# Layer 0's routed experts, over all tokens or over lists of the chosen tokens

### Which function is being tuned?

```python
def _L0_ffn_ref(x, router_w, router_b, w1, b1, w2, b2):
    B, S, HID, DFF, E, K = (4, 256, 128, 512, 8, 256)
    b, s, h = x.shape
    xf = x.reshape(-1, h)
    logits = xf @ router_w + router_b
    scores = jax.nn.softmax(logits, axis=-1)
    G, idx = jax.lax.top_k(scores.T, K)
    toks = xf[idx]
    h1 = jax.nn.relu(jnp.einsum('ekh,ehf->ekf', toks, w1) + b1[:, None, :])
    eo = jnp.einsum('ekf,efh->ekh', h1, w2) + b2[:, None, :]
    contrib = (eo * G[..., None]).reshape(-1, h)
    y = jnp.zeros_like(xf).at[idx.reshape(-1)].add(contrib)
    return y.reshape(b, s, h)
...
xn = _layernorm(x, axis=-1)
s = _L0_attn_ref(xn, ...)
g = _silu(_L0_ffn_ref(xn, ...))
x = x + s * g
```

### What was edited?

Layer 0's experts no longer run over all tokens. A new phase, `slot_lists_phase`, comes directly behind the choice. It ranks each expert's chosen tokens (a running count by two matmuls and a shift-and-add over the 32 tiles), splits the rank into two digits of 16, and multiplies one-hot forms of the digits by token number and by score in 32 accumulating matmuls; the two lists (2048 token numbers, 2048 scores) go through DRAM to get one slot to a partition. Then `chosen_experts_phase` gathers each expert's 2 x 128 rows of the normed tokens by indirect DMA, runs the expert on 256 columns, and adds the weighted results to `gated_sum` in DRAM by indirect DMA with addition; the two scatters of an expert start when those of the expert before have landed. A copy of the normed tokens goes to DRAM and `gated_sum` is zeroed while the linear attention runs; the weights of all 8 experts are loaded during the choice; the sums come back into SBUF by a load issued in the MLP's phase. `gate_bias_phase` and the call of `expert_phase` over 8 experts are gone.

```diff
--- before.py
+++ after.py
@@ -780,7 +780,7 @@
                                 add_down(b)
 
 
-def mix_phase(nc, phase, m):
+def mix_phase(nc, phase, m, g_loaded):
 
     with Scope(nc, phase) as s:
         sg = s.sb("sg", [P, 2, 512])
@@ -790,6 +790,7 @@
 
         @block.scalar
         def _(act):
+            act.wait_ge(g_loaded, 16)
             with act.Fori(0, NB // 2) as i:
                 for k in range(2):
                     n = i * 2 + k
@@ -915,7 +916,7 @@
             act.activation(rows[:, :], ps[0:12 * 6, 0:P], ACT.Copy).then_inc(kept, 1)
 
 
-def expert_choice_phase(nc, phase, m, n_experts, capacity):
+def expert_choice_phase(nc, phase, m, n_experts, capacity, mark, ahead):
 
 
 
@@ -925,7 +926,6 @@
     TRIED = 3
     with Scope(nc, phase) as s:
         score = s.sb("score", [P, NT, E])
-        mark = s.sb("mark", [P, NT, E])
         marks = s.sb("marks", [P, TRIED, NT, E])
         equal = s.sb("equal", [P, NT, E])
         within = s.sb("within", [P, NT, E])
@@ -946,6 +946,11 @@
         over = lambda x: x.unsqueeze(1).to_broadcast([P, NT, E])
         flat = lambda x: x[:, :, :].rearrange("p t e -> p (t e)")
 
+        @block.sync
+        def _(sp):
+            for to, of, sem in ahead:
+                sp.dma_start(to, of).then_inc(sem, 16)
         @block.scalar
         def _(act):
             act.wait_ge(exp_in, 1)
@@ -1009,6 +1014,204 @@
             link(dve.tensor_tensor(within[:, :, :], within[:, :, :], equal[:, :, :], ALU.mult))
             link(dve.tensor_tensor(mark[:, :, :], mark[:, :, :], within[:, :, :], ALU.add))
             link(dve.tensor_tensor(m.GATE[:, :, 0:E], mark[:, :, :], score[:, :, :], ALU.mult))
+def slot_lists_phase(nc, phase, m, mark, n_experts, token_of, share_of):
+    E = n_experts
+    N, CHUNKS = 16, 4
+    PER = NT // CHUNKS
+    with Scope(nc, phase) as s:
+        total = s.sb("total", [P, NT, E])
+        sums = [s.sb(f"sums{k}", [P, NT, E]) for k in range(2)]
+        rank = s.sb("rank", [P, NT, E])
+        whole, high_i, low_i = (s.sb(x, [P, NT, E], I32) for x in ("whole", "high_i", "low_i"))
+        high, low = s.sb("high", [P, NT, E]), s.sb("low", [P, NT, E])
+        token_i, token = s.sb("token_i", [P, NT], I32), s.sb("token", [P, NT])
+        block_i, block = s.sb("block_i", [P, E, N], I32), s.sb("block", [P, 2, E, N])
+        is_high, is_low = s.sb("is_high", [P, NT, E, N]), s.sb("is_low", [P, NT, E, N])
+        named = s.sb("named", [P, NT, 2, E, N])
+        own = s.sb("own", [P, 2, E, N])
+        lists = s.sb("lists", [P, 2, N])
+        by_tile = s.sb("by_tile", [2 * N, P])
+        prefix, totals, summed, turned = (s.banks(x, 1)[0] for x in ("prefix", "totals", "summed", "turned"))
+        step, counted, numbered, one_hot, token_named, share_named, summed_ready, lists_ready, stored, loaded, turned_ready = map(
+            s.sem, ("step", "counted", "numbered", "one_hot", "token_named", "share_named", "summed_ready", "lists_ready", "stored", "loaded", "turned_ready"))
+        blk = s.enter_context(nc.Block())
+        flat = lambda x: x[:, :, :].rearrange("p t e -> p (t e)")
+        MOST = NT * P // SLOTS
+        tiles = lambda c: slice(c * PER, (c + 1) * PER)
+        count = m.place[:, MOST:MOST + N].unsqueeze(1).to_broadcast([P, PER * E, N])
+        rows = lambda x, c: x[:, tiles(c), :, :].rearrange("p t e n -> p (t e) n")
+        wide = lambda x, c: x[:, tiles(c), :].rearrange("p t e -> p (t e)").unsqueeze(2).to_broadcast([P, PER * E, N])
+        @blk.tensor
+        def _(pe):
+            pe.matmul(totals[:, 0:NT * E], m.ones[:, :], flat(mark), start=True, stop=True).then_inc(counted, 1)
+            pe.matmul(prefix[:, 0:NT * E], m.before[:, :], flat(mark), start=True, stop=True).then_inc(counted, 1)
+            for c in range(CHUNKS):
+                pe.wait_ge(share_named, c + 1)
+                pe.wait_ge(token_named, c + 1)
+                for t in range(c * PER, (c + 1) * PER):
+                    last = pe.matmul(summed[:, 0:2 * E * N], is_high[:, t, :, :].rearrange("p e n -> p (e n)"), named[:, t, :, :, :].rearrange("p k e n -> p (k e n)"),
+                                     start=(t == 0), stop=(t == NT - 1))
+            last.then_inc(summed_ready, 1)
+            pe.wait_ge(loaded, 16)
+            pe.transpose(turned[:, 0:2 * N], by_tile[:, :], m.ident[0:2 * N, 0:2 * N]).then_inc(turned_ready, 1)
+        @blk.gpsimd
+        def _(pool):
+            pool.iota(token_i[:, :], pattern=[[P, NT]], base=0, channel_multiplier=1).then_inc(numbered, 1)
+            pool.iota(block_i[:, :, :], pattern=[[-N, E], [0, N]], base=0, channel_multiplier=1).then_inc(numbered, 1)
+            for c in range(CHUNKS):
+                pool.wait_ge(one_hot, c + 2)
+                pool.tensor_tensor(named[:, tiles(c), 0, :, :].rearrange("p t e n -> p t (e n)"), is_low[:, tiles(c), :, :].rearrange("p t e n -> p t (e n)"),
+                                   token[:, tiles(c)].unsqueeze(2).to_broadcast([P, PER, E * N]), ALU.mult).then_inc(token_named, 1)
+        @blk.sync
+        def _(sp):
+            sp.wait_ge(lists_ready, 1)
+            sp.dma_start(m.lists.rearrange("k (p n) -> p k n", n=N), lists[:, :, :]).then_inc(stored, 16)
+            sp.wait_ge(stored, 16)
+            sp.dma_start(by_tile[:, :], m.lists.rearrange("k (i p) -> (k i) p", p=P)).then_inc(loaded, 16)
+        @blk.vector
+        def _(dve):
+            link = chained(dve, step)
+            dve.wait_ge(numbered, 2)
+            dve.tensor_copy(token[:, :], token_i[:, :]).then_inc(one_hot, 1)
+            link(dve.tensor_copy(block[:, 0, :, :], block_i[:, :, :]))
+            link(dve.tensor_scalar(block[:, 1, :, :], block[:, 0, :, :], float(N), None, ALU.is_lt))
+            link(dve.tensor_scalar(block[:, 0, :, :], block[:, 0, :, :], 0.0, None, ALU.is_ge))
+            link(dve.tensor_tensor(block[:, 0, :, :], block[:, 0, :, :], block[:, 1, :, :], ALU.mult))
+            link(dve.tensor_copy(block[:, 1, :, :], block[:, 0, :, :]))
+            dve.wait_ge(counted, 1)
+            link(dve.tensor_copy(flat(total), totals[:, 0:NT * E]))
+            link(dve.memset(sums[0][:, 0:1, :], 0.0))
+            link(dve.tensor_copy(sums[0][:, 1:, :], total[:, 0:NT - 1, :]))
+            for n, shift in enumerate((1, 2, 4, 8, 16)):
+                x, y = sums[n % 2], sums[(n + 1) % 2]
+                link(dve.tensor_tensor(y[:, shift:, :], x[:, shift:, :], x[:, 0:NT - shift, :], ALU.add))
+                link(dve.tensor_copy(y[:, 0:shift, :], x[:, 0:shift, :]))
+            dve.wait_ge(counted, 2)
+            link(dve.tensor_tensor(flat(rank), prefix[:, 0:NT * E], flat(sums[1]), ALU.add))
+            link(dve.scalar_tensor_tensor(out=rank[:, :, :], in0=rank[:, :, :], scalar=1.0, in1=mark[:, :, :], op0=ALU.add, op1=ALU.mult))
+            link(dve.tensor_scalar(rank[:, :, :], rank[:, :, :], -1.0, None, ALU.add))
+            link(dve.tensor_copy(whole[:, :, :], rank[:, :, :]))
+            link(dve.tensor_single_scalar(high_i[:, :, :], whole[:, :, :], 4, ALU.logical_shift_right))
+            link(dve.tensor_single_scalar(low_i[:, :, :], whole[:, :, :], N - 1, ALU.bitwise_and))
+            link(dve.tensor_copy(high[:, :, :], high_i[:, :, :]))
+            link(dve.tensor_copy(low[:, :, :], low_i[:, :, :]))
+            for c in range(CHUNKS):
+                dve.tensor_tensor(rows(is_low, c), wide(low, c), count, ALU.is_equal).then_inc(one_hot, 1)
+                link(dve.tensor_tensor(rows(is_high, c), wide(high, c), count, ALU.is_equal))
+                dve.tensor_tensor(named[:, tiles(c), 1, :, :], is_low[:, tiles(c), :, :], m.GATE[:, tiles(c), 0:E].unsqueeze(3).to_broadcast([P, PER, E, N]),
+                                  ALU.mult).then_inc(share_named, 1)
+            dve.wait_ge(summed_ready, 1)
+            link(dve.tensor_tensor(own[:, :, :, :].rearrange("p k e n -> p (k e n)"), summed[:, 0:2 * E * N], block[:, :, :, :].rearrange("p k e n -> p (k e n)"), ALU.mult))
+            dve.tensor_reduce(lists[:, :, :], own[:, :, :, :].rearrange("p k e n -> p k n e"), AX, ALU.add).then_inc(lists_ready, 1)
+            dve.wait_ge(turned_ready, 1)
+            dve.tensor_copy(token_of[:, :], turned[:, 0:N])
+            dve.tensor_copy(share_of[:, :], turned[:, N:2 * N])
+def chosen_experts_phase(nc, phase, m, n_experts, nf, token_of, share_of, w, bias, w_loaded):
+    E = n_experts
+    HALF = nf * P
+    with Scope(nc, phase) as s:
+        rows = s.sb("rows", [P, 2 * E, P])
+        xt = s.sb("xt", [P, 2, 2 * P])
+        h = s.sb("h", [P, 2, nf, 2 * P])
+        y = s.sb("y", [P, 4, P])
+        turned = s.banks("turned", 2)
+        up = [s.banks(f"up{k}_", 2) for k in range(2)]
+        down = s.banks("down", 2)
+        gathered = [s.sem(f"gathered{i}") for i in range(2 * E)]
+        turned_ready, xt_ready, up_ready, h_ready, down_ready, biased, y_ready, added = map(
```

(99 more changed lines are left out.)

### What did one profiled run look like?

One profiled execution on the slowest core, in us unless ns is written; L12 is line 12 of the kernel. 1 busy time (PEld: TensorE's weight loads), 2 busy tenths in 40 slices (PEclk: granted clock), 3 DMA queues, 4 the chain that ended last, 5 costly groups with the idle time before them and its releaser, 6 DMA issues. The chain is left out here.

```text
span 4385.3 us, 69311 instructions
## 1 busy us (share of the span) xinstructions
PE 3106.6 (71%) x23097; PEld 1956.3 (45%) x23097; DVE 2242.6 (51%) x4981; ACT 1383.8 (32%) x2575; POOL 996.9 (23%) x999
## 2 busy tenths in 40 slices
PE   6999616999943506792467399999883546599894
PEld 3555514677731405341134244444452335477563
DVE  4555573111147391698442766666225378411565
ACT  4444202333324000001233245555442332243332
POOL 0000000000000462200323055555241664000131
PEclk9999857999966557896689599999995778599997
DMA  5000000000000112000022200000121100002112
GB/s 189 1 1 0 1 4 5 15 10 10 5 0 3 40 38 39 1 0 0 4 66 59 50 9 9 9 9 9 50 59 48 38 2 1 11 16 109 28 46 75
DMA packets 132526, 116.90 MB, mean 27 GB/s; under 512 B 54874, under 2 KB 111929, under 8 KB 131564
## 3 DMA queue, kind: packets, MB, share of 16 engines
q1 hardware_dynamic: 119244, 88.84, 7.1%
q0 software_dynamic: 13088, 25.60, 1.8%
HBM read 67.62 MB, written 48.39 MB: 26 GB/s over the span
## 5 line engine op out<-in xcount | busy, mean ns | idle before, releaser
L2325 DVE CUSTOM_DVE_ANT_0 decayed_sd<-decayed_ring,decayed_decay 128x512 f32<-128x512 f32 x512 | 332.0, 688 | 184.2 <-PE decayed_ring L2182 184.2
L441 POOL DMA_INDIRECT rows_out<-experts_y,experts_tok x217 | 211.9, 976 | 651.0 <-DVE experts_y L535 447.5
L2307 ACT ACTIVATE decayed_pt<-decayed_ring 128x512 f32<-128x512 f32 x512 | 278.1, 595 | 242.3 <-PE decayed_ring L2202 242.3
L690 PEld LDWEIGHTS experts_down<-experts_w,experts_h 128*128 128x128 f32 x2048 | 263.9, 192 | 107.3 <-issue 103.7
L2182 PE MATMUL decayed_ring<-decayed_k,decayed_q_own 32*128 32x512 f32 x1024 | 289.6, 668 | 2.9 <-ACT decayed_k L2286 2.9
L758 DVE SCALAR_TENSOR_TENSOR L0c_G<-experts_down,all_gate,L0c_G 128x128 f32 x256 | 85.6, 351 | 371.4 <-PE experts_down L690 370.4
L724 ACT ACTIVATE experts_h<-experts_up,experts_w 128x512 f32<-128x512 f32 x256 | 175.9, 687 | 281.3 <-PE experts_up L679 279.9
L690 PE MATMUL experts_down<-experts_w,experts_h 128*128 128x128 f32 x2048 | 264.7, 275 | 0.0
L679 PE MATMUL experts_up<-all_XNT,experts_w 128*128 x512 | 259.0, 598 | 5.4 <-DMA experts_w<-in_L_experts 5.4
L1720 PE MATMUL fir_ps<-fir_padded,fir_diag 128*128 128x512 f32 x480 | 209.2, 598 | 25.0 <-POOL fir_diag L1694 25.0
L2129 POOL TENSOR_TENSOR decayed_near<-decayed_sd,decayed_top 128x512 f32<-128x512 f32 x128 | 133.7, 1045 | 273.7 <-DVE decayed_top L2325 273.7
(11 more groups left out here) (516 smaller groups left out, 6944.2 us busy)
## 6 DMA issues: line engine op xcount, KB each, us to landing
rows_in<-linear_zero SPq DMA_DIRECT2D x55, 264.0 KB, 3.9
experts_tok<-rows_in SPq DMA_DIRECT2D x217, 66.0 KB, 1.8
L3w_w<-in_L_experts SPq DMA_DIRECT2D x1, 6912.0 KB, 20.6
L3w_up_bias<-bias_rows SPq DMA_DIRECT2D x1, 4608.0 KB, 31.1
experts_w<-in_L_experts SPq DMA_DIRECT2D x8, 514.0 KB, 3.5
L1c_rows<-rows_out SPq DMA_DIRECT2D x16, 256.0 KB, 5.3
L2c_rows<-rows_out SPq DMA_DIRECT2D x16, 256.0 KB, 5.2
L3c_rows<-rows_out SPq DMA_DIRECT2D x16, 256.0 KB, 5.1
```

The costliest lines, as they stand in the source:

```text
L441: pool.indirect_dma_start(m.rows_out, bass.IndirectOffsetOnAxis(tok[:, q, P:P + 1].bitcast(U32), 0), y[:, q, :], None, bounds_check=2 * NT ...
L690: last = pe.matmul(down[b % 2][:, t * P:(t + 1) * P], h[:, b % 2, f, t * P:(t + 1) * P], w2, start=(f == 0 and t == 0), stop=(f == nf - 1) ...
L2307: act.activation(pt[:, y % 2, i, :], bank("far", 4 * y + i)[:, :], ACT.Exp).then_inc(exp_ready, 1)
L2325: dve.tensor_tensor_reduce(out=sd[:, x % 2, g, :], in0=bank("score", 4 * x + g)[:, :], in1=decay[:, qt, :], scale=1.0, scalar=-3.0e38, op0 ...
```

### What were the times without the change?

| | before |
|---|---|
| median of 3 runs (lowest to highest) | 4383.38 us (4374.59 to 4384.84) |
| the profiled execution, its time | 4387.07 us |
| its span | 4385.3 us |
| TensorE (PE) busy | 3106.6 us, 71% of the span |
| VectorE (DVE) busy | 2242.6 us, 51% |
| ScalarE (ACT) busy | 1383.8 us, 32% |
| GpSimd (POOL) busy | 996.9 us, 23% |
| mean bandwidth of the DMA engines | 27 GB/s |

### What happened to the run time?

The kernel now needs 8.5% less time.

| | before | after |
|---|---|---|
| median, 4 runs each (lowest to highest) | 4382.93 us (4374.59 to 4384.84) | 4007.73 us (4003.11 to 4011.59) |
| the profiled execution: span | 4385.3 us | 4003.6 us |
| TensorE busy | 3106.6 us | 2690.6 us |
| VectorE busy | 2242.6 us | 2183.5 us |
| GpSimd busy | 996.9 us | 1040.7 us |

The ratio after to before is 0.9147, with a 95% interval of 0.9131 to 0.9163: the kernel is 8.5% faster, by 375 us in the medians and by 381.7 us between the two profiled executions.

What follows compares the result with a forecast made beforehand. It took TensorE to bound the dense experts and the scatter chain the listed ones. 4383 - 484 + 40 (lists) + 80 (listed experts) + 3 (transfers) = 4022 us; it predicted 4025 us, 8 times in 10 between 3988 and 4070.

Steps and rivals of the forecast that it cites:

- What was removed: Layer 0's dense experts and bias phase: 455 us of experts plus most of 31 us ahead, some 484 us, all on the path.
- The lists at 40 us: New list phase ahead of the MLP: on the path, its operations, passes, matmuls, DRAM transfers and borders together about 40 us.
- The chained small operations: In the lists: about 25 chained VectorE operations of the size of the 420 ns one, 10 us.
- The twelve passes over 1024 elements: In the lists: twelve passes, some 1.2 us each, 14 us; GpSimd's products beside them, 10 us hidden.
- The tail of matmuls and the mask: At the lists' end: last matmuls, block mask and reduction, 6 us.
- the round trip through DRAM: In the lists: a store and a load of small pieces, 1.8 us or more each, with their issue 6 us.
- The listed experts at 80 us: The listed experts' phase: bound by scatters rather than TensorE, about 80 us with gathers, start and end.
- a chain of scatters: Listed experts: two issues of about 1 us, landing and the addition's reading, 6 to 8 us an expert, 56 for eight.
- The gathers: Listed experts: 16 gathers on GpSimd ahead of the scatters, 16 us.
- Start and end: Listed experts' phase: its start and end, included in the about 80 us beside scatters and gathers.
- TensorE's clock: Listed experts: 28 us of TensorE at full clock, near 57 at the 0.50 that stretches with gaps show.
- The hidden transfers at 3 us: Token store, zeros, weights and load of the sums: under other phases, given 3 us.

### Why was the prediction right, and which terms were off?

**The cause.** The change makes the kernel 375 us faster (4382.93 to 4007.73 us, ratio 0.9147, interval 0.9131 to 0.9163) because layer 0's experts no longer run over rows that the choice throws away: 2048 rows in place of 32768. With 4 of the 8 dense experts alone left in the kernel before, its time fell by 227 us and TensorE's busy time in that stretch from 450.77 to 225.83 us, so that phase was bound by TensorE's work on the rows; it had waited for weights once, for 5.4 us. What replaces it costs 106 to 108 us: with the lists and the listed experts left out of the changed kernel it took 3899.2 us, 108.5 us less, and the stretch from the choice to the norm ahead of the MLP 110.3 in place of 215.7 us.

**What was removed: right.** The prediction took 484 us, the dense experts' 455 us and most of the bias phase, all on the path since phases follow one another. Between the norm behind the MLP and the mix 482.1 us went.

**The lists at 40 us: right in the total by luck, as its errors cancel.** They took 38.7 us. The chained small operations took 8.4 us where 10 were forecast. The twelve passes over 1024 elements were put at 14 us, with GpSimd's products hidden beside them; they took 20.5 us, as four of them were held up by GpSimd and took 2.80 us each. That they were held up, and are not slow by themselves, was shown by moving the products to VectorE: the same pass then took 1.22 us. The tail of matmuls and the mask took 4.9 us where 6 were forecast, the round trip through DRAM with the last transposition and copies 4.0 us where 6 were, and the phase border about 1 us where 3 were.

**The listed experts at 80 us: the mechanism right, the size off, and the larger part of the 17 us by which 4025 us was too high.** They took 67 us. The prediction held that a chain of scatters bounds them, each pair waiting for the landing of the one before, and not TensorE. Two runs show that. With the scatters of odd and even experts going into separate sums, so that nothing waits for the last landing, and with twice the result buffers, the phases were 11.4 us shorter (a pair every 3.72 in place of 5.40 us) and the kernel took 3993.5 us. With each up and down matmul of these experts done twice they grew by 10.0 us where TensorE had 24.3 us more to do. The term that was mis-sized is the chain: 6 to 8 us an expert were forecast, 56 us for eight, and it was 5.40 us, 43 us for eight. It is made of two issues of 1.55 us with 0.30 us between and 2.0 us of waiting for the landing. The prediction had guessed what the addition costs; with scatters that write in place of adding it was measured: 0.58 us more of issue a scatter and 1.1 us more to land, and 13.1 us for the phase. The gathers went the other way: 16 us were forecast from about 1 us each, and they took 20 us, since GpSimd leaves 0.30 us between two issues of 0.94 us. Start and end took some 4 us where 8 were left for them.

**TensorE's clock: a bound that was not reached.** The prediction put TensorE at near 57 us should the granted clock be 0.50 (the 1.2 GHz level) throughout. It was 0.50 from 646.2 to 655.0 us, where TensorE stood idle most of the time, 1.00 (the 2.4 GHz level) from 664.0 to 673.0, and 0.78 on average over the stretch, and TensorE was busy 37.1 of 67.2 us. Whether 57 us of it would still have stayed behind the scatters no run shows; it is doubtful, for with the matmuls doubled TensorE was busy 61.4 us, the scatters waited 22.1 us for results, and the phases were 10.0 us longer.

**The hidden transfers at 3 us: no cost was seen.** Without the two phases but with all transfers, the choice began at 516.4 us, as in the kernel before, and the stretch from the choice to the norm took 110.3 us (110.0 before).

In sum: -482.1 and +105.7 us, with -1.6 and +0.4 us around them, make -377.6 us; the forecast of these terms was -361 us. Of the 16.6 us between them 13 are the listed experts. The 1.6 us are scatter, as the choice began between 514.6 and 516.5 us in eight traces. The 4.1 us by which layers 1 to 3 were shorter in the one trace are scatter, as eight traces of that unchanged code lie between 3141.4 and 3148.7 us.

Two rules of the Trainium skill bear on this. The Trainium skill's page "SBUF — State Buffer", section "Who interferes with whom", says that a VectorE instruction with two inputs in SBUF contends with a GpSimd instruction that reads SBUF, and that the pair of ports the two engines share is an exclusive lock: whoever issues first gets it for the whole instruction, and the other is blocked. VectorE's side of the trace agrees: GpSimd's product issues at 618.12 us behind VectorE's comparison, which ends at 619.17; it ends at 620.93, and VectorE's product, issued at 619.20, ends 1.07 us after that, at 622.00, near the 1.22 us that it takes alone. By the rule GpSimd's product would itself have stood still until 619.17; whether it did no run shows, as none has it without VectorE beside it. An estimate by that rule, with the four products held up by 1.58 us each as measured (2.80 less 1.22), makes the lists' term 6 us larger. And the Trainium skill's page "DMA: Bandwidth & Descriptors", section "Rules for kernel authors", says that another write to the bytes of an adding transfer may be lost while it is under way, so that one waits for the earlier transfer's semaphore; that is the wait that the chain here is made of. No run here tried to drop it on one sum.

### What carries over to other kernels?

Price a sparse form of a dense stage by what takes over the bound, not by the rows that go: TensorE's sixteenth would have been 28 us, and the stage costs 67 us, by issues and landings of small transfers, and its lists 39, by passes of VectorE. Where scatters that add must wait for one another, count per pair the issues, the gap between them and the wait that is left of the landing (here 1.55 + 0.30 + 1.55 + 2.0 us); a second target that is summed later takes the wait away, at the price of the summing, which was not measured here. Work given to GpSimd need not run beside VectorE's: here a product handed to it held up VectorE's own, and a chunk took 5.1 us in place of the 4.7 us of VectorE alone. Look for two-input operations of both engines at the same time before counting either as hidden.

### What did the hardware show that was not expected?

- An indirect scatter that adds took GpSimd 1.55 us to issue and 3.3 us to land, the same scatter without the addition 0.97 and 2.2 us.
- VectorE's product of 128x1024 took 2.80 us beside a product of GpSimd, and 1.22 us without; GpSimd's took 2.81 us, and for the first 1.05 us of it (618.12 to 619.17 us) VectorE's comparison was still running, which was not slowed (1.22 us).
- Between two indirect issues of GpSimd lie 0.30 us, gathers and scatters alike, so 16 gathers of 0.94 us took 20 us.
- TensorE was busy half as long for half of the dense experts, to 0.2% (225.83 against 450.77 us), at a granted clock of 0.99 in both.
